# A new order for the beginning of a fused attention and feed-forward kernel, with stacks made by way of device memory

### What is the reference?

```
x = x + tanh(g_xattn) * xattn(layernorm(x), ctx, Wq, bq, Wkv, bkv, Wo, bo)
#   q = x Wq^T + bq;  k, v = ctx Wkv^T + bkv;  att = softmax(q k^T / sqrt(32));  out = (att v) Wo^T + bo
x = x + tanh(g_ffn) * ffn(layernorm(x), w1, b1, w2, b2)
#   h = relu(x w1^T + b1);  out = quant(quant8(h) quant8(w2)^T + quant16(b2))
```

### What was edited?

The tables of beats change for the second pair of maxima in every chunk, and chunks 0 and 1 get tables of their own (`..._OWN`). The maxima of the two pairs go to separate halves of `smax`. The query stack is written to device memory whole and read back with one DMA for each part and group of heads (1 write and 6 reads for 12 copies); for the keys of sequences 1 to 3 the same is done, with one write for all. The keys of sequence 0 are stacked by matmuls with an identity and ScalarE copies, and their blocks by VectorE copies. The loads, sums and scales at the start stand in another order, and only two of the four query products of chunk 0 are ahead of the grid. On TensorE `lift_left` stands ahead of `value`.

```diff
-STACK_AT = [-8, -2]
-MAX_AT = [-10, -9, -8, -7, -6, -5, -4, -3, 2, 3, 4, 5, 6, 7, 8, 9]
-SHIFT_AT = [-3, 9]
-FIRST_MAX_AT = [-10, -9, -8, -7, -6, -5, -4, -3, -2, -1, 0, 1, 2, 3, 4, 5]
-FIRST_SHIFT_AT = [-3, 5]
-KBLK_AT = [-18]
+STACK_OUT_AT = [-8, -4]
+STACK_IN_AT = [-7, -3]
+MAX_AT = [-10, -9, -8, -7, -6, -5, -4, -3, -2, -1, 2, 3, 4, 5, 10, 11]
+SHIFT_AT = [-3, 11]
+KBLK_AT = [-15]
...
+MAX_OWN = {0: [-12, -11, -10, -9, -8, -7, -6, -5, -4, -3, -2, -1, 0, 1, 2, 3], 1: [18, 19, 20, 21, 22, 23, 24, 25, 27, 29, 30, 30, 33, 34, 38, 39]}
+SHIFT_OWN = {0: [-4, 4], 1: [26, 42]}
+LN1_STAT_OWN = {1: [-1, 1, 3, 5]}
+LN1_APPLY_OWN = {1: [1, 4, 6, 7]}
+XSPLIT_OWN = {1: [3, 7, 11, 11]}
+XTURN_OWN = {1: [5, 10, 15, 15]}
+Q_OWN = {1: [16, 17, 21, 27]}
+STACK_OUT_OWN = {1: [19, 27]}
+STACK_IN_OWN = {1: [21, 31]}
...
+KV_STEPS = {4: [-4, -4, -3, -2], 5: [-1, 1, 1, 2], 6: [3, 5, 5, 6], 7: [5, 5, 6, 7], 8: [8, 8, 9, 9], 9: [9, 10, 10, 11], 10: [11, 12, 12, 12], 11: [14, 15, 15, 16], 12: [18, 19, 19, 19]}
+Q_STEPS = {2: [-12, -11, -10, -9], 3: [-8, -7, -6, -5]}
+KSTACK_AT = {0: -12, 1: -11, 2: -10, 3: -9, 4: -8, 5: -7, 6: -6, 7: -5}
+KEYS_OUT_AT = {0: 21}
+GATE_AT = {0: -4}
+BIAS_AT = {0: -3}
+W1_SUM = {1: -9, 2: -7, 3: -2}
+WQ_HI = {0: -8}
+WQ_LO = {0: -1}
+W_FOLD = {0: 1}
+WO_HI = {0: 15}
+WO_LO = {0: 18}
+W1_HI = {0: 11, 1: 20, 2: 24, 3: 30}
+W1_LO = {0: 13, 1: 26, 2: 26, 3: 38}
+W2_LOAD = {0: 27, 1: 47, 2: 49, 3: 53}
+W2_PART = {0: 43, 1: 49, 2: 52, 3: 56}
...
-            def q_stack(c, pair):
+            def q_out(c, pair):
                 sp.wait_ge(q_lo, c * KT + 2 * pair + 2)
+                sp.dma_start(q_rows[pair].rearrange("a p m n -> p a m n"), qparts[:, :, 2 * pair:2 * pair + 2, :]
+                             ).then_inc(stack_out[pair], DMA)
+
+            def q_in(c, pair):
+                sp.wait_ge(stack_out[pair], (c + 1) * DMA)
                 lifted_before(c, pair)
-                for g in range(GH):
-                    for r in range(STACK):
-                        sp.dma_start(qstack[DH * r:DH * r + DH, 8 * pair + g:8 * pair + 8:GH, :],
-                                     qparts[DH * g:DH * g + DH, r // 2, 2 * pair:2 * pair + 2, :]
-                                     ).then_inc(stack_in[pair], DMA)
+                rows = q_rows[pair].rearrange("a (g d) m n -> a d m g n", g=GH)
+                for r in range(STACK):
+                    for m in range(2):
+                        sp.dma_start(qstack[DH * r:DH * r + DH, 8 * pair + GH * m:8 * pair + GH * m + GH, :],
+                                     rows[r // 2, :, m]).then_inc(stack_in[pair], DMA)
...
+            def keys_out_all(n):
+                sp.wait_ge(kv_lo, EARLY + KT)
+                sp.dma_start(k_rows.rearrange("a p m k -> p a m k"), kst[:]).then_inc(keys_out, DMA)
+
             def keys_stacked(b, pair):
-                if b:
-                    lifted_before(b * CPB, pair)
-                for dst, src in key_blocks(b, pair):
-                    sp.dma_start(dst, src).then_inc(kcat_in[pair], DMA)
+                sp.wait_ge(keys_out, DMA)
+                lifted_before(b * CPB, pair)
+                rows = k_rows.rearrange("a (g d) m k -> a d m g k", g=GH)
+                for r in range(STACK):
+                    for m in range(2):
+                        sp.dma_start(kcat[DH * r:DH * r + DH, 8 * pair + GH * m:8 * pair + GH * m + GH, 0:NK],
+                                     rows[r % 2, :, 2 * pair + m, :, b * NK:(b + 1) * NK]).then_inc(kcat_in[pair], DMA)
...
+            sp.dma_start(wq_raw, wq_t).then_inc(w_in["wq"], DMA)
+            for dst, src in ((bias_in[:, 0:4], bq), (bias_in[:, 4:8], bk),
+                             (bias_in[:, 8:12], bv.rearrange("(p k) -> p k", p=P))):
                 sp.dma_start(dst, src).then_inc(w_in["bias"], DMA)
+            sp.dma_start(wo_raw, wo_t).then_inc(w_in["wo"], DMA)
+            for n in range(2):
+                w1_load(n)
             sp.dma_start(bv32, bv.partition_broadcast(P)).then_inc(w_in["bv"], DMA)
-            sp.dma_start(wq_raw, wq_t).then_inc(w_in["wq"], DMA)
-            for dst, src in ((gates[:, 0:1], g_xattn.partition_broadcast(P)),
-                             (gates[:, 1:2], g_ffn.partition_broadcast(P)), (b1_sb[:], b1),
-                             (gbo[:], bo.partition_broadcast(P)), (y32[:], b2.partition_broadcast(P))):
-                sp.dma_start(dst, src).then_inc(w_in["small"], DMA)
+            for n in range(2, 4):
+                w1_load(n)
             for t in range(TILES):
                 x_load(1, t)
-            keys_diagonal(0, 0)
-            q_stack(0, 0)
+            for dst, src in ((gates[:, 0:1], g_xattn.partition_broadcast(P)),
+                             (gates[:, 1:2], g_ffn.partition_broadcast(P))):
+                sp.dma_start(dst, src).then_inc(w_in["gates"], DMA)
+            for dst, src in ((gbo[:], bo.partition_broadcast(P)), (b2_raw, b2.partition_broadcast(P)), (b1_sb[:], b1)):
+                sp.dma_start(dst, src).then_inc(w_in["small"], DMA)
+            q_out(0, 0)
+            q_in(0, 0)
...
+            def stack_keys(n):
+
+                pair, g = divmod(n, GH)
+                if n == 0:
+                    pe.wait_ge(row_set, 3)
+                    pe.wait_ge(cleared, 1)
+                if g == 0:
+                    pe.wait_ge(kv_lo, 2 * pair + 2)
+                if n >= 2:
+                    pe.wait_ge(kcat_set, n - 1)
+                for r in range(STACK):
+                    last = pe.matmul(stack_bank[n % 2][DH * r:DH * r + DH, 0:HK], ident16[:, DH * g:DH * g + DH],
+                                     kst[:, r % 2, 2 * pair:2 * pair + 2, 0:NK], start=True, stop=True)
+                last.then_inc(kstacked, 1)
...
+                run(lift_left, LEFT_AT, beat)
                 run(value, VALUE_AT, beat)
-                run(lift_left, LEFT_AT, beat)
                 run(lift_main, MAIN_AT, beat)
-                run_maxima(rank, FIRST_MAX_AT, MAX_AT, beat)
-                kv_steps(keys_values, beat)
-                run(lambda c, m: query(c, m) if c else None, Q_AT, beat)
-                run(project, O_AT, beat)
+                run(rank, MAX_AT, beat, MAX_OWN)
+                once(stack_keys, KSTACK_AT, beat)
+                steps_of(Q_STEPS, first_query, beat)
...
+            def stack_keys(n):
+                pair, g = divmod(n, GH)
+                act.wait_ge(kstacked, n + 1)
+                nc.scalar.copy(kcat[0:96, 8 * pair + g:8 * pair + 8:GH, 0:NK],
+                               stack_bank[n % 2][0:96, 0:HK].rearrange("p (h k) -> p h k", h=2)).then_inc(kcat_set, 1)
+
+            def gate(n):
+                act.wait_ge(w_in["gates"], 2 * DMA)
+                nc.scalar.activation(sc[:, 8:10], gates[:], ACT.Tanh).then_inc(gate_done, 1)
...
                 move_turned(t)
-            act.dma_start(wo_raw, wo_t).then_inc(w_in["wo"], DMA)
-            for n in (0, 1, 3):
-                w1_load(n)
-            act.wait_ge(w_in["small"], 5 * DMA)
-            nc.scalar.activation(sc[:, 8:10], gates[:], ACT.Tanh).then_inc(gate_done, 1)
-            act.wait_ge(cleared, 2)
+            act.wait_ge(cleared, 1)
             magnitudes(4)
-            for n in (0, 1, 3):
-                magnitudes(n)
+            magnitudes(0)
             for n in range(KT):
                 keys_values(n)
-            first_keys_stacked(0)
-            for m in range(KT):
+            for m in range(2):
                 query_hi(0, m)
-            first_keys_stacked(1)
...
+            def first_blocks():
+                dve.wait_ge(kv_hi, KT)
+                dve.wait_ge(cleared, 1)
+                for h in range(GH):
+                    nc.vector.tensor_copy(kblk[DH * h:DH * h + DH, :, h * NK:(h + 1) * NK],
+                                          kst[DH * h:DH * h + DH, 0, :, 0:NK]).then_inc(kblk_set, 1)
```

More of the change, by code:

```diff
@@ L216, in build @@
         ffn_done, ffn_moved, out_ready = sem("ffn_done"), sem("ffn_moved"), sem("out_ready")
-        w_in = {n: sem("in_" + n) for n in ("bias", "bv", "small", "ctx", "wq", "wk", "wv", "wo")}
+        w_in = {n: sem("in_" + n) for n in ("bias", "bv", "gates", "small", "ctx", "wq", "wk", "wv", "wo")}
         w1_in = [sem(f"w1_in{n}") for n in range(4)]
         w2_in = sem("w2_in")
-        cleared, ident_zero = sem("cleared"), sem("ident_zero")
+        cleared, row_set, ident_zero = sem("cleared"), sem("row_set"), sem("ident_zero")
+        kblk_set, kstacked, kcat_set, bias_set = sem("kblk_set"), sem("kstacked"), sem("kcat_set"), sem("bias_set")
         chain = sem("chain")
@@ L234, in build, with run @@
         W1_ORDER = sorted(W1_HI, key=W1_HI.get)
-        def run(stage_fn, at, b):
+        def run(stage_fn, at, b, own={}):
+            for c, beats in own.items():
+                for k, beat in enumerate(beats):
+                    if beat == b:
+                        stage_fn(c, k)
             for k, r in enumerate(at):
```

(146 more changed lines are left out.)

151 lines of the change are left out of this document (68 added, 83 removed).

### What does the profiler show before the change?

The page is one execution under the profiler, slowest core; times in us unless marked ns, Lnnn a source line. Parts: engine busy times, 40 slices in busy tenths (PEclk is TensorE's granted clock), DMA queues, the critical chain, the costliest instruction groups (busy, mean ns, idle before and its releaser), DMA issues.

```text
span 1662.4 us, 23615 instructions
## 1 busy us (share of the span) xinstructions
PE 1538.4 (93%) x8552; PEld 695.3 (42%) x8552; DVE 941.5 (57%) x1303; ACT 812.9 (49%) x1187; POOL 864.2 (52%) x916
## 2 busy tenths in 40 slices
PE   5765599999989999999989999999989999999998
PEld 3321244444434444444434444444434444444443
DVE  6667546465565656566565746556564655646231
ACT  2355465454535555454625545464535545553511
POOL 1465547364464746465465746465464646545320
PEclk8986899999999999999999999999999999999999
DMA  7243444344442434344352443343343444332110
GB/s 277 61 137 80 112 137 110 112 98 114 77 125 77 114 103 99 108 105 118 72 133 73 105 124 93 104 109 101 90 101 109 99 108 102 90 96 78 48 51 26
DMA packets 249879, 169.30 MB, mean 102 GB/s; under 512 B 165484, under 2 KB 214948, under 8 KB 248100
## 3 DMA queue, kind: packets, MB, share of 16 engines
q1 hardware_dynamic: 247124, 162.08, 37.3%
q10 hardware_dynamic: 2640, 5.72, 0.9%
HBM read 73.36 MB, written 33.55 MB: 64 GB/s over the span
## 4 chain that ended last, share of the span: by engine, by line
PE 56%; DVE 13%; SPq 13%; POOL 6%; issue 5%; DMA 4%; ACT 2%; ACTq 1%; DVEq 0%
PE ring L471 34%; PE ring L643 13%; SPq L354 5%; SPq L331 3%; DVE y L941 3%; PE m_ps L555 2%; DMA resid<-in_x 2%; DVE smax L919 2%; PE s_ps L582 2%; SPq L363 2%; DVE xn L990 2%; DVE resid L981 2%; POOL resid L1086 2%; DVE bns L964 2%; POOL pmain L1054 2%
## 5 line engine op out<-in xcount | busy, mean ns | idle before, releaser
L471 PE MATMUL ring<-late_a,w 128*128 128x512 f16 x3072 | 698.7, 380 | 7.6 <-DMA late_a<-x 7.6
L471 PEld LDWEIGHTS ring<-late_a,w 128*128 128x128 f16 x3072 | 297.8, 98 | 359.7 <-issue 23.8
L1054 POOL TENSOR_TENSOR pmain<-p,pmain 128x512 f16<-128x512 f32 x256 | 304.6, 1192 | 143.2 <-ACT p L727 141.5
L748 ACT ACTIVATE late_b<-ring,b_sb,wsc 128x512 fp8e4<-128x512 f32 x256 | 199.3, 779 | 335.3 <-PE ring L471 335.3
L919 DVE TENSOR_REDUCE smax<-m_ps 128x4 f32<-128x616 f32 x256 | 202.8, 792 | 193.9 <-PE m_ps L555 193.6
L941 DVE RECIPROCAL y<-d_ps 128x256 f32<-128x256 f32 x128 | 224.0, 1750 | 90.6 <-PE d_ps L601 90.6
L727 ACT ACTIVATE p<-s_ps,prob_log,sc 128x512 f32<-128x512 f32 x320 | 247.7, 774 | 0.0
L643 PE MATMUL ring<-w,late_b 128*128 128x512 fp8e4 x1024 | 229.6, 380 | 1.4 <-ACT late_b L748 0.9
L1054 POOL TENSOR_TENSOR pleft<-p,pleft 128x512 f16<-128x512 f32 x64 | 75.1, 1173 | 245.9 <-ACT p L727 245.9
L724 ACT ACTIVATE pmain<-s_ps,prob_log,sc 128x512 f16<-128x512 f32 x256 | 198.0, 774 | 0.9 <-PE s_ps L582 0.9
L471 PE MATMUL ring<-wo,yT 128*128 128x512 f16 x768 | 177.9, 382 | 0.0
(11 more groups left out here) (144 smaller groups left out, 1418.4 us busy)
## 6 DMA issues: line engine op xcount, KB each, us to landing
qstack<-qparts SPq DMA_DIRECT2D x384, 64.0 KB, 2.1
pstack<-left_rows SPq DMA_DIRECT2D x192, 128.0 KB, 2.6
xin<-in_x SPq DMA_DIRECT2D x64, 256.0 KB, 3.2
left_rows<-pleft SPq DMA_DIRECT2D x64, 256.0 KB, 3.1
resid<-in_x SPq DMA_DIRECT2D x64, 256.0 KB, 3.1
out_x<-resid SPq DMA_DIRECT2D x64, 256.0 KB, 2.7
resid<-in_w_t SPq DMA_DIRECT2D x4, 1024.0 KB, 5.2
qstack<-negT SPq DMA_DIRECT2D x128, 2.0 KB, 1.7
```

What stands on the lines that cost most here:

```text
L471: last = pe.matmul(dst, lhs(a, k), rhs(b, k), start=(k == 0 and p == 0), stop=(k == n_k - 1 and p == 2))
L748: nc.scalar.activation(hT[:, j, :], ring_bank("h", c, j)[:], ACT.Relu, bias=b1_sb[:, j:j + 1], scale=wsc[:, j // 4, 1:2], saturate=False). ...
L1054: nc.gpsimd.tensor_tensor(part[:, 1, :], p32[:, n % 2, :], part[:, 0, :], ALU.subtract).then_inc(prob_lo, 1)
```

### How fast was the old version?

| | before |
|---|---|
| median of 3 runs | 1660.89 us (1660.31 to 1663.74) |
| the profiled execution's own time | 1664.15 us |
| its span in the profile | 1662.4 us |
| TensorE (PE) busy | 1538.4 us, 93% |
| VectorE (DVE) busy | 941.5 us, 57% |
| ScalarE (ACT) busy | 812.9 us, 49% |
| GpSimd (POOL) busy | 864.2 us, 52% |
| DMA traffic | 169.30 MB, 249879 packets |

### What did the forecast say?

It took TensorE to set the end over the whole run, with about 80 us of waiting in the first 240 us. Terms of 43 us together, less 6 us, gave 37 us of gain: 1624 us, range 1596 to 1650.

### What happened to the run time?

Change in run time: -2.9%.

| | before | after |
|---|---|---|
| median | 1661.13 us (4 runs) | 1613.89 us (1612.67 to 1614.09, 4 runs) |
| ratio after / before, 95% interval | | 0.9712 [0.9698, 0.9727] |
| span of the profiled execution | 1662.4 us | 1610.9 us |

The kernel is 47.2 us faster. The page of the kernel after: busy time and share of the span, and the 40 slices (40.3 us each now).

A forecast was written before the change was run, and what follows sets the result against it.

The forecast's parts named there:

- ScalarE no longer stands behind the gates and two of its sums: At the start, two sums instead of four ahead of the key copies and gates later, against TensorE's 12.0 us wait: about 9 us.
- Stacked keys of the first sequence without DMA issues: First 240 us: ScalarE's key-stack issuing, 9 us of the chain of waits, goes to matmuls with short copies: about 7 us net.
- Shorter issuing of the first query stacks: First 240 us: SyncE's query-stack issuing, 14 us of the chain; 12 issues a pair become 7, device-memory trip added: about 6 us.
- A weight part loaded early: First 240 us: a late weight load, 5.4 us on the chain of waits, is issued at the start: 5 us.
- The left lifting ahead of the values, and own spacing for chunks 0 and 1: First 240 us: ScalarE works while GpSimd ends its parts (9.2 us wait), spacing against 22.7 us behind maxima: 8 us.
- Three waits at the changes of sequence: After 240 us: waits for stacked left probabilities, 16.3 us, while SyncE issues stacks; half the issues save about 8 us.
- The way to the other side: SyncE's write waits delay left probabilities 3 us in each of 16 chunks, 35 us regained: 1674 us; chance of slower 0.06.
- the 6 us taken off: Whole sum: part of the gain returns as other waits, since VectorE, ScalarE and SyncE have their own work between: minus 6 us.

### Why was the prediction right?

The forecast was 37 us of gain (1624 us, range 1596 to 1650); 47.2 us were measured (1661.13 to 1613.89 us). The main cause is of the kind it named: TensorE waited behind DMA copies that SyncE and ScalarE issued one by one. Put back singly into the new kernel, the direct copies cost 13.3 us (queries), 9.8 us (keys of sequences 1 to 3) and 3.7 us (keys of the first sequence), 26.8 us if they add up. Where it put that gain is borne out less well: of the same copies, put back singly, 11.5 us stand before the first store of output and 19.8 us behind it. In the profiled executions, whose differences add up to 51.8 us, the first store starts 38.7 us earlier, and 13.1 us are gained behind it. The part in front of the first store was not isolated whole, and it is not shown that queues carry most of it: single undoings in the new kernel put the first store back by 7.0 us (queries stacked by direct copies), 11.1 us (chunk 1 at the usual beats), 4.5 us (first keys by copies that ScalarE issues) and 2.2 us (values first), 24.8 us if they add up. About 14 us of the beginning were not tested singly, among them the two deferred sums, the early weight loads and the key blocks copied by VectorE; what carries them stays open.

Term by term:

- *ScalarE no longer stands behind the gates and two of its sums: 9 us.* Right in mechanism, not as a separate term. (The load that lasted until 31 us was not that of the gates but the broadcast of the second bias, which was counted on the same semaphore.) In the old kernel with only ScalarE's order changed (all four sums moved behind the key issues) the 12.0 us wait fell to 3.1, but the time by 3.2 us only: the first main lifting came 1.9 us earlier, since the key issues and the sums still stood in the same queue.
- *Stacked keys of the first sequence without DMA issues: 7 us.* Right in kind; with those 24 issues put back into the new kernel it was 3.7 us slower, about half of the forecast.
- *Shorter issuing of the first query stacks: 6 us.* The size fits, the place does not, and that is luck. With direct query copies in the new kernel the first store came 7.0 us later, but the first main lifting was not later at all (50.4 against 51.1 us) and the first hidden product by 1.5 us only; the rest came behind it, most of it in one wait of 4.4 us for ScalarE at 226 us.
- *A weight part loaded early: 5 us.* Not tested alone. The wait for that load is gone from the new kernel.
- *The left lifting ahead of the values, and own spacing for chunks 0 and 1: 8 us.* The sum was about right, the reasons were not: values first again gave 1614.9 us, no difference. Chunk 1 at the usual beats cost 8.0 us, but the waits for maxima in the first 240 us, against which the spacing was set, are 21.9 us after 22.7 (these 240 us hold more of the work now). In the old kernel the 9.2 us wait for GpSimd was read as the price of the order on TensorE; most of it went without that order (3.2 us are left with the values first again).
- *Three waits at the changes of sequence: half of 16.3 us.* Mis-sized, and the largest miss. The waits went wholly. With the maxima at their old places and all else of the change, the part behind the first store is 26.6 us shorter than before (1366.0 to 1339.4 us). The query and the key stacks each carry about 10 us: with either one by direct copies in the new kernel the part took 9.5 or 10.3 us more. They were not put back together, and what carries the other 7 us stays open. A wait of 5.9 us also had a cost beside itself: in 455 to 465 us of the kernel before the granted clock was 0.74 and in the next 10 us 0.92, so part of each stretch ran at the lower level of 1.2 GHz. The four products of the stacked probabilities right behind that wait took 0.63 us each, where the median is 0.38. The rows give the stretch, its length, the busy time of PE, PEld, DVE, ACT and POOL, the granted clock, the DMA share and GB/s:

```profile
455.00:465.00 10.00, 4.10 (x31) 1.58 (x32) 2.05 (x4) 0.00 (x0) 8.06 (x10) 0.74 0.70 184
465.00:475.00 10.00, 7.99 (x48) 3.39 (x41) 9.83 (x15) 4.45 (x7) 7.63 (x10) 0.92 0.33 66
475.00:485.00 10.00, 10.00 (x48) 4.54 (x47) 9.16 (x14) 5.78 (x9) 8.15 (x9) 1.00 0.29 67
```

The Trainium skill, "TensorE: Matmul & The Clock Gate", section "What's actually happening", says that the clock has only these two levels, and that "the default state is throttled, and activity releases the throttle"; the trace agrees, with 0.74 in the stretch of the wait and 1.00 in the stretch where TensorE was busy throughout. With the keys by direct copies in the new kernel no wait at a change of sequence was longer than 2.1 us; the granted clock stayed at 1.00 at the first and the third change and fell to 0.94 and 0.89 in the two stretches from 810 to 830 us, at the second.

- *Nothing said of the moved maxima in every chunk.* This was the missing term, and it had the other sign: with the second pair of maxima at its old beats the new kernel took 1601.64 us instead of 1613.89, by ratios 13.3 us faster. Two of the new places fall among the moves of the feed-forward output on VectorE, and TensorE idles 1.9 us there in each chunk, where it idles 1.2 us with the old places. The waits for maxima behind 250 us are 25.8 against 14.6 us, and these 11.2 us are nearly all of the 11.5 us by which the two profiled spans differ.
- *The way to the other side (SyncE blocked until each write lands, so that the left probabilities come late).* It did not happen. SyncE does wait for its writes of queries to land, 36.3 us in 13 waits behind 240 us, but TensorE has no wait for left probabilities there.

The forecast gain was 10 us too small, with two errors that partly cancelled: behind the first store all but the moved maxima was worth three times what was put down (26.6 against 8 us, of which the stacks put back singly show 19.8), and the moved maxima, not in the sum, took half of that back (13.5 us). For the beginning 35 us of terms, less the 6 us taken off, stood against 38.7 us by the first store. That the total came out within 10 us is in part luck.

The Trainium skill, "DMA: Bandwidth & Descriptors", section "Anatomy of one DMA — SWDGE (gpsimd) path", says of copies issued from GpSimd that the fixed cost is completion latency rather than setup. For these copies from SyncE both are seen: 0.60 us in the queue and a median of 2.1 us from issue to landing. The next copy is issued every 0.64 us, before the last has landed, so landings overlap and issues do not; twenty-four of them in a row held SyncE for 15 us at a change of sequence, and that is what TensorE waited behind.

### What carries over to other kernels?

Count the instruction queue that issues DMA as an engine of its own: add up its issues between two things that must be in time, at the place where they bunch (here the change of sequence), not over the average chunk. Here a trip through device memory paid, though its reads landed later (3.0 against 2.1 us), because it took half as many issues, and shorter ones (0.43 against 0.60 us). And take each piece of a large change back alone: here one piece of a change that gained 47 us cost 13, and a move that only reordered one queue shortened a wait by 9 us and the time by 3.

### What did the runs show of the hardware that was not expected?

- A copy between SBUF tiles with 32 partitions of 2 KB each took SyncE 0.597 us to issue; a read from device memory of twice the bytes into the same tile took 0.432 us. The landing was slower instead, 3.0 against 2.1 us. A transposing DMA took 1.26 us of the queue.
- In the kernel after, TensorE idles 7.2 us before the first hidden product and starts at 160.15 us; the view of waits names no releaser. It is SyncE's queue again: the product needs eight transposed blocks, and the last was issued at 157.6 us and landed 2.4 us later, at 160.0. From 142.3 to 158.8 us the queue held these eight, of about 1.25 us each, with the left probabilities between them, and 2.9 us of waiting for ScalarE and GpSimd. The same holds in the kernel before (issued at 194.2 us, landed 2.5 us later, start at 196.76).

```profile
L362 SPq DMA_TRANSPOSE late_a<-x x1: 1190/1190/1190, 157.6 to 157.6; - x1
DMA to landing us min/median/max: 2.4/2.4/2.4
```
